# Normalisations of x and y placed behind products in two feed-forward stages, and x transposed into another bank in one of them

**Trace summary.** One profiled execution on the slowest core, in us unless ns is written; L12 is line 12 of the kernel. 1 busy time (PEld: TensorE's weight loads), 2 busy tenths in 40 slices (PEclk: granted clock), 3 DMA queues, 4 the chain that ended last, 5 costly groups with the idle time before them and its releaser, 6 DMA issues. The chain is left out here.

```text
span 2318.8 us, 47375 instructions
## 1 busy us (share of the span) xinstructions
PE 2124.5 (92%) x18132; PEld 1265.5 (55%) x18148; DVE 1401.2 (60%) x3866; ACT 1094.3 (47%) x1779; POOL 723.6 (31%) x1413
## 2 busy tenths in 40 slices
PE   6786999999997999997999969999969999899998
PEld 4533777777774444443666644444436666444443
DVE  6965566676665555553888847777648888221211
ACT  3422455555553444442577743333327777432322
POOL 2233344444442001012577630010145765210100
PEclk9998999999999999998899989999979999999999
DMA  2001000000000000002433300000033333000000
GB/s 64 1 7 52 3 3 3 3 3 3 3 3 15 1 0 1 0 1 68 119 105 103 104 15 0 1 1 1 0 106 102 107 98 87 1 5 9 5 9 9
DMA packets 56034, 70.85 MB, mean 31 GB/s; under 512 B 8258, under 2 KB 43682, under 8 KB 55298
## 3 DMA queue, kind: packets, MB, share of 16 engines
q1 hardware_dynamic: 54834, 66.55, 10.1%
q0 software_dynamic: 976, 1.28, 0.3%
HBM read 52.88 MB, written 14.68 MB: 29 GB/s over the span
## 5 line engine op out<-in xcount | busy, mean ns | idle before, releaser
L1294 DVE TENSOR_REDUCE L3a_neg_max<-L3a_R 128x4 f32<-128x1024 f32 x128 | 154.6, 1219 | 34.0 <-PE L3a_R L1098 33.3
L1294 DVE TENSOR_REDUCE L2a_neg_max<-L2a_R 128x4 f32<-128x1024 f32 x128 | 154.6, 1219 | 33.0 <-PE L2a_R L1098 32.4
L379 PE MATMUL L1f_Y<-L1f_hidden,ffn_weights 128*128 128x512 f32 x320 | 162.2, 596 | 1.1 <-ACT L1f_cwT L599 1.1
L445 ACT ACTIVATE L2f_activated<-L2f_G,zero 128x512 f32<-128x512 f32 (+1 forms) x104 | 71.4, 687 | 188.4 <-PE L2f_C L370 145.0
L503 DVE TENSOR_TENSOR L1f_hidden<-L1f_C,L1f_activated 128x512 f32<-128x512 f32 x128 | 88.5, 691 | 117.8 <-ACT L1f_activated L445 116.9
L445 ACT ACTIVATE L1f_activated<-L1f_G,ffn_weights 128x512 f32<-128x512 f32 x128 | 87.9, 687 | 143.8 <-PE L1f_C L370 143.4
L1185 ACT ACTIVATE L2a_expT<-L2a_R,zero 128x1024 f32<-128x1024 f32 x128 | 139.9, 1111 | 32.0 <-PE L2a_R L1110 31.8
L1185 ACT ACTIVATE L3a_expT<-L3a_R,zero 128x1024 f32<-128x1024 f32 x128 | 139.9, 1111 | 31.8 <-PE L3a_R L1110 31.5
L495 DVE SCALAR_TENSOR_TENSOR L3f_hidden<-L3f_U,ffn_weights,L3f_activated 128x512 f32<-128x512 f32 x32 | 23.8, 746 | 214.1 <-ACT L3f_activated L445 214.1
L363 PE MATMUL L1f_G<-L1f_xnT,ffn_weights 128*128 128x512 f32 x280 | 143.1, 596 | 0.0
L1518 PE MATMUL L1a_G<-L1a_3R_R_and_4z_u,L1a_R_and_u 64*64 64x72 f32 x3072 | 120.6, 226 | 18.0 <-DVE L1a_3R_R_and_4z_u L1772 14.0
(11 more groups left out here) (489 smaller groups left out, 4852.8 us busy)
## 6 DMA issues: line engine op xcount, KB each, us to landing
L2a_q_stack<-L2a_scratch SPq DMA_DIRECT2D x32, 288.0 KB
L2a_k_stack<-L2a_scratch SPq DMA_DIRECT2D x96, 96.0 KB
L3a_q_stack<-L3a_scratch SPq DMA_DIRECT2D x32, 288.0 KB
L3a_k_stack<-L3a_scratch SPq DMA_DIRECT2D x96, 96.0 KB
L2a_scratch<-L2a_parts SPq DMA_DIRECT2D x32, 192.0 KB, 3.5
L3a_scratch<-L3a_parts SPq DMA_DIRECT2D x32, 192.0 KB, 3.5
ffn_weights<-in_L1f_w SPq DMA_DIRECT2D x2, 1024.0 KB, 6.7
ffn_weights<-in_L3f_h SPq DMA_DIRECT2D x2, 1024.0 KB, 8.0
```

The lines of the kernel that those rows point to most:

```text
L379: ins = pe.matmul(Y[:, :], w, hid[0:items[k].rows, items[k].buffer, :], start=j == 0, stop=j == len(down) - 1 and not more)
L445: eng.activation(out, gate_bank(s, k)[0:it.rows, :], it.func, bias=core.zero[0:it.rows, :] if it.bias is None else it.bias, scale=1.0 if i ...
L1294: dve.tensor_reduce(nmax[:, n % 2, c // 4, c % 2, at:at + 4], src, AX.X, ALU.max, negate=True)\
```

**Timings so far.**

- time, median of 3 runs: 2326.3 us (2322.47 to 2328.78)
- the profiled execution's own time: 2320.64 us, span 2318.8 us
- TensorE (PE) busy: 2124.5 us, 92% of the span
- VectorE (DVE) busy: 1401.2 us, 60%
- ScalarE (ACT) busy: 1094.3 us, 47%
- GpSimd (POOL) busy: 723.6 us, 31%
- stretch 130 to 204 us, most of L0f: PE 67.91, DVE 48.92, ACT 25.37, POOL 25.18 of 74.00 us, granted clock 1.00
- stretch 1465 to 1660 us, within L2f: PE 189.47, DVE 143.12, ACT 66.49, POOL 17.29 of 195.00 us, granted clock 1.00

**Computes.**

```python
x = x + _layernorm(_L0_attn_ref(_layernorm(x), ...))
x = x + _layernorm(_L0_ffn_ref(_layernorm(x), L0_ffn_w_gate, L0_ffn_w_up, L0_ffn_w_down))   # "L0f"
x = x + _layernorm(_L1_attn_ref(_layernorm(x), ...))
x = x + _layernorm(_L1_ffn_ref(_layernorm(x), ...))
x = x + _layernorm(_L2_attn_ref(_layernorm(x), ...))
x = x + _layernorm(_L2_ffn_ref(_layernorm(x), ...))                                          # "L2f"
x = x + _layernorm(_L3_attn_ref(_layernorm(x), ...))
x = x + _layernorm(_L3_ffn_ref(_layernorm(x), ...))
```

```python
g = jnp.einsum('nh,eih->nei', x, w1)
u = jnp.einsum('nh,eih->nei', x, w3)
hact = jax.nn.silu(g) * u * combine[:, :, None]
y = jnp.einsum('nei,ehi->nh', hact, w2)
shared = jnp.einsum('ni,hi->nh', jax.nn.silu(x @ ws1.T) * (x @ ws3.T), ws2)
```

**Change tried.** In L0f and L2f VectorE's normalisation of x moves from ahead of the first product to between the first and the second, and the normalisation of y from directly behind its statistics to behind the third product. A stage with neither a router nor deep items, which is L0f alone, transposes x into the bank C0, which it does not use otherwise, in place of T, and there the transposes of x no longer wait for y's normalisation. The transposes of y get a wait for the normalisation of the y before.

```diff
@@ ffn_stage
+        X = T if router or deep else C[0]
+        X_tok = X[:, :].rearrange("p (t f) -> p t f", t=tiles)
@@ TensorE
                     pe.wait_ge(norms.xn_done, n + 1)
-                    wait(pe, norms.yn_done, n - 1)
+                    if X is T:
+                        wait(pe, norms.yn_done, n - 1)
                     for t in range(tiles):
-                        ins = pe.transpose(T_tok[:, t, :], norms.xn[:, s, t, :], core.ident[:, :])
+                        ins = pe.transpose(X_tok[:, t, :], norms.xn[:, s, t, :], core.ident[:, :])
@@
                     pe.wait_ge(yT_done, n + 1)
+                    wait(pe, norms.yn_done, n)
@@ ScalarE
-                    eng.activation(xnT_of(n), T[:, :], ACT.Copy).then_inc(xnT_done, 1)
+                    eng.activation(xnT_of(n), X[:, :], ACT.Copy).then_inc(xnT_done, 1)
@@ VectorE
                         if k == at["post"] and not first:
                             norms.post_statistics(dve, n - 1, 1 - s, T_tok, y_transposed)
+                        if k == at.get("post_normalise", at["post"]) and not first:
                             norms.post_normalise(dve, n - 1, 1 - s, T_tok)
@@ ffn0 (L0f)
-              dict(post=0, pre=2, statistics=0, normalise=0), core.loaded("L0f"), prepare=dequantise)
+              dict(post=0, pre=2, statistics=0, normalise=1, post_normalise=2), core.loaded("L0f"), prepare=dequantise)
@@ ffn2 (L2f)
-    ffn_stage(nc, core, "L2f", items, down, dict(post=1, pre=3, statistics=0, normalise=0, logits=4, exp=4,
+    ffn_stage(nc, core, "L2f", items, down, dict(post=1, pre=3, statistics=0, normalise=1, post_normalise=2, logits=4, exp=4,
               route=4, pieces=2, experts=12), core.loaded("L2f"),
```

**Estimate beforehand.** TensorE was taken to set the pace in both stages, its waits of 5.9 and 7.1 us capping the gain at 13.0 us (0.56%). Terms of -4.9 and +3.5 us summed to -1.4 us: 2324.9 us, range 2318.0 to 2330.0.

**After the run.** The edit hardly moved the run time (-0.16%).

| | before | after |
|---|---|---|
| median of 12 runs | 2326.68 us (2322.27 to 2329.16) | 2321.32 us (2318.72 to 2324.64) |
| ratio after / before | | 0.9984, 95% interval 0.9976 to 0.9992 |
| span of the profiled execution | 2318.8 us | 2322.2 us |

The ratio is worth -3.7 us (0.0016 x 2326.68), the interval -5.6 to -1.9 us: a small gain, clear of noise, within 0.3%.

A forecast was written before the change was run, and what follows sets the result against it.

The forecast's parts named there:

- the transposes of x no longer wait: First feed-forward: transposes of x start at 153.74 instead of 154.58 us; 0.7 us won in each of seven blocks, 4.9 us.
- The new wait for the third product: First feed-forward: TensorE waits for the third product, ready at about 155.16 us; an estimated 0.15 us lost a block.
- x has a bank of its own: First feed-forward: x goes to a free bank, so its transposes need not wait for y; 0.84 us a block before.
- x's normalisation, 1.12 us, leaves idle time: Second routed stage: second product about 0.6 us later, y's normalisation ends 0.45 to 0.6 us later; 3.5 us lost in all.
- The third product ahead of y's normalisation: Second routed stage: the third product fills the 1.40 us that y's normalisation waited for GpSimd, helping VectorE but not y.
- The sum of the two stages: Whole kernel: -4.9 us from the first feed-forward and +3.5 us from the second routed stage give -1.4 us.
- The strongest way to end slower: Routed stage loses 7.8 us, third product's wait eats the first feed-forward's gain: 2334 us; chance of ending slower 0.08.
- The condition set for a gain of over 0.3%: Whole kernel: faster by over 0.3% would need a gain in the routed stage too; chance of ending faster 0.13.

**Why the prediction was right, and what it missed.**

The kernel is 3.7 us faster (ratio 0.9984, 0.9976 to 0.9992; median 2321.32 us); forecast were 2324.9 us, a gain of 1.4 us, and most likely no move beyond 0.3%. The main cause of the outcome: the change wins 4.9 us in the first feed-forward, where TensorE's wait of 0.84 us a block for the bank gives way to one of 0.2 us for the third product, and loses 2.8 us in the second routed stage, where x's normalisation now holds up the second product. That is -2.1 us of the -3.7 measured, inside the interval of -5.6 to -1.9. The traces hold another 2.0 us, a difference in TensorE's clock behind the first feed-forward; that the change brings it is not shown.

The forecast gain of 1.4 us lies just outside the interval. That the time fell inside the forecast range of 2318.0 to 2330.0 us says little, since that range is wider than the whole change; what bears the forecast out is the two stages.

1. *In the first feed-forward the transposes of x no longer wait; 0.7 us of the 0.84 us per block are won, 4.9 us in all.* Right in mechanism, and in size partly by luck. With that stage changed alone its seven blocks took 63.2 us instead of 68.0, and the kernel 6.0 us less (4.0 to 8.1). The new wait for the third product, put at 0.15 us, measured 0.21, which would leave 0.63 us a block. The 0.70 came out because the sum behind the transposes of x followed them by 0.43 us where they had not been held up (153.50 to 153.93 us) and by 0.51 in the kernel before (154.58 to 155.09), a term that the forecast did not have.

```profile
155.09 1.98 PE L379 MATMUL L0f_Y<-L0f_hidden,ffn_weights 128*128 128x512 f32 x4
```

2. *What wins there: x has a bank of its own.* This was half of it; the forecast did not ask what the bank would do without the order. With the bank alone the time did not fall (1.0007, 0.9999 to 1.0016): TensorE made the transposes at once and then waited 0.91 us at the next sum, since the product that it needs stood on VectorE behind y's normalisation, which itself waits 1.40 us for GpSimd. With the order alone the stage became 21.8 us longer: the transposes then waited 2.9 us a block for the later normalisation, which cost 13.2 us, and in five of seven blocks TensorE's clock fell, which cost 8.4 us. The Trainium skill (Perfetto Trace Analysis, Optimizing Tensor Performance, Matmuls) says that independent matmul groups should rotate through different PSUM banks so that one bank is emptied while another is filled. This case's runs agree only with an addition: one more bank bought nothing until VectorE, which empties the old one, no longer held up a product of the same block by doing so.

3. *In the second routed stage x's normalisation, 1.12 us, leaves idle time for a place between the first two products, where only 0.52 us are idle; y's normalisation comes later, TensorE's wait grows by about 0.5 us a block, 3.5 us in all.* Right in mechanism, a little too dear (y's normalisation was forecast 0.45 to 0.6 us later): 0.42 us a block, 2.8 us over the stage (274.0 to 276.8 us; the wait rose from 7.1 to 10.0 us). The estimate was 1.12 - 0.52 = 0.6 us at most; VectorE's records overlap by 0.08 us at both ends of the moved operation (1426.31 against 1426.39 and 1427.33 against 1427.41 in the trace after), which takes the 0.6 to 0.44. With this stage changed alone the kernel was 2.6 us slower (0.7 to 4.7). Putting x's normalisation back ahead of the first product, and leaving the rest, took the stage back to 274.0 us and the kernel to 0.9967 (0.9955 to 0.9980).

4. *The third product ahead of y's normalisation helps VectorE but not y.* Right: with x back in its old place y's normalisation came 4.03 us behind the second product with the third product in between, as it had without. It took the place of the 1.40 us wait for GpSimd and cost nothing: the stage took 274.0 us with it and without it.

5. *The sum of the two stages is the change of the kernel.* Neither borne out nor refuted: the two stages give -2.1 us (4.9 won, 2.8 lost), measured were -3.7, and the interval (-5.6 to -1.9 us) holds both. The forecast had no term for TensorE's clock behind the first feed-forward, and there the traces differ. In 24 to 36 us after that stage TensorE was granted 0.50 to 0.54 of full speed in all four traces in which the stage took 68 us or more, and 0.86 to 0.89 in all four in which it took 63 us, with the same work ahead of that. The next stage got going 3.7 us earlier in these, and 1.7 us were lost again behind it. Why stays open. The fuller work of the shorter stage may keep the clock; or it may hang on the moment at which the clock falls behind that stage, which parts the eight traces just as well (1.3 to 2.4 us behind the last transposes of y against 3.1 to 3.7 us). A run that delayed the shorter stage by 8.59 us of added writes kept the early clock, but its clock also fell at 3.1 us, so it does not choose between the two.

6. *The strongest way to end slower: the routed stage loses the whole 1.12 us a block, and the third product's wait eats the gain of the first stage.* Neither came: 0.42 us and 0.2 us. The condition set for a gain of over 0.3%, a gain in the routed stage too, is not borne out as it stands: with x's normalisation put back there that stage took its old 274.0 us, and the kernel's ratio was 0.9967, with an interval (0.9955 to 0.9980) that lies on both sides of 0.3%.

**What to carry to other kernels.**

Before an engine's wait is taken away, look for the next wait that hangs on the same work: here the bank alone gained nothing, the new order alone made the first feed-forward 21.8 us longer, and the two together won 4.9 us. The second routed stage got the new order without the bank, and lost 2.8 us; whether a bank of its own would help there no run tried.

Where engines run in program order, as here, an operation that moves costs about its length less the idle time at its new place (1.12 - 0.52 us, measured 0.42 us); its old place, if that was idle, gave nothing back, and what fitted into a wait for another engine (here the 1.40 us for GpSimd) was free. Each stage wants a run of its own: with only x's normalisation put back in the routed stage that stage took 274.0 us instead of 276.8, and the kernel's ratio to the one before was 0.9967 instead of 0.9984, though the intervals of the two ratios overlap.

**What the runs showed of the hardware that was not expected.**

Equal waits did not always cost TensorE its clock. With the new order alone TensorE stood idle for 2.9 us in each of the seven blocks of the first feed-forward; in five of them the granted clock over the block was 0.87, and in the block between the first two of these it stayed at 1.00, with the same instructions (13.35 us and 11.67 us). With 0.84 us idle in 9.8 us, in the kernel before, it stayed at 1.00 throughout.

Busy time did not always win it back. Behind that stage, in the kernel before, TensorE was recorded as busy for 12.00 of 12 us with a granted clock of 0.52; in the changed kernel the clock in the same stretch was 0.89. The difference, 3.7 us at one stage's start and 1.7 us the other way at its end, is as large as the change that was to be measured.
